# Layer 1 MoE of an attention and MoE chain in 22 full chunks of hidden rows, with the gates applied ahead of the down product

## The edit

Layer 1's call of `moe` is replaced by a function of its own, `joined_moe`. The 16 x 176 = 2816 hidden rows are cut into 22 chunks of 128 rows that pay no heed to where an expert ends. The gates are transposed to rows, split in high and low parts, and a selector matmul (32 rows, 256 columns) gives, for each chunk, each hidden row the gate of its expert, for all tokens. VectorE multiplies the hidden values by them, and all chunks add up in one PSUM bank for each half of the tokens. In the down product, the high hidden values meet the high and the low weights in one matmul of 512 columns, whose two halves are added at the end; the low hidden values meet the high weights in one of 256 columns. The high and low parts of the weights are now the two halves of one tensor. Gate and up are made 4 chunks ahead. GpSimd makes the low parts of the hidden values, and VectorE those of pieces 5 and 8 and of all from 9 on. The gates are needed before the first down product, and are now computed before the first hidden values on VectorE. On the host, the weights are packed in the new order.

```diff
-    c.wh = c.sb("moe_wh", [P, ring], F32R)
-    c.wl = c.sb("moe_wl", [P, ring], F32R)
+    c.whl = c.sb("moe_whl", [P, 2, ring], F32R)
+    c.wh, c.wl = c.whl[:, 0, :], c.whl[:, 1, :]
...
-    c.rings = {"L0": MoeWeights(c, "L0", 8, 2), "L1": MoeWeights(c, "L1", 24, 5),
+    c.rings = {"L0": MoeWeights(c, "L0", 8, 2), "L1": MoeWeights(c, "L1", 22, 5),
...
+    late.append((c.gate_sel[:], d["c_gate_sel"]))
...
+def joined_moe(c, name, inp, E, TOP, after):
+    nc = c.nc
+    ring = c.rings[name]
+    U = ring.pieces
+    LOOK, NEXT = 4, 2
+    SG, HF, SETS, GU = 4, 6, 3, 4
+    DVE_FIRST, POOL_FIRST, DVE_LAST = (5,), (6, 7), (8,)
+    following = NextAttention(c, after)
+    late = range(inp.ready, B)
...
+        parts = sb("parts", [P, B, 2 * E], F32R)
+        rows = sb("rows", [2 * E, T], F32R)
+        sel = sb("sel", [2 * E, U * P], F32R)
+        sg = [sb(f"sg{p}", [P, T]) for p in range(SG)]
+        hf = [sb(f"hf{p}", [P, T]) for p in range(HF)]
+        hh = [sb(f"hh{p}", [P, T], F32R) for p in range(SETS)]
+        hl = [sb(f"hl{p}", [P, T], F32R) for p in range(SETS)]
+        psGU = [ps(f"psGU{p}", [P, 2, T]) for p in range(GU)]
+        psY = [ps(f"psY{t}", [P, 2, DM]) for t in range(B)]
+        psKV = [ps(f"psKV{b}", [P, 2, DM]) for b in range(B)]
+        turned = [psGU[GU - B + b][:, 0, :] for b in range(B)]
+        logits = [psY[b][:, 0, 0:E] for b in range(B)]
+        gates = [psKV[b][:, 0, :] for b in range(B)]
...
+                def gate_up(u):
+                    pe.wait_ge(ring.s_hi, u + 1)
+                    pe.wait_ge(ring.s_lo, u + 1)
+                    wait(pe, s_h, u - GU + 1)
+                    bank = psGU[u % GU]
+                    parts_ = [(k, a, b) for a, b in ((c.wh, xh), (c.wl, xh), (c.wh, xl)) for k in range(KC)]
+                    order = [(half, j) for half in range(2) for j in range(3 * KC)]
+                    if u == 0:
+                        pe.wait_ge(inp.s_xh, B)
+                        order = [(half, j) for js in (range(2 * KC), range(2 * KC, 3 * KC)) for half in range(2) for j in js]
+                    for n, (half, j) in enumerate(order):
+                        if u == 0 and n == 4 * KC:
+                            pe.wait_ge(inp.s_xl, B)
+                        k, a, b = parts_[j]
+                        last = mm(bank[:, half, :], unit_w(a, u, (half * KC + k) * P, P), b[:, k, :],
+                                  start=n == 0 if u == 0 else j == 0, stop=j == len(parts_) - 1, skip_group_check=u == 0)
+                    last.then_inc(s_u, 1)
+                def turn_gates():
+                    pe.wait_ge(s_cw, 1)
+                    pe.wait_ge(s_lc, 1)
+                    for b in range(B):
+                        last = nc.tensor.transpose(psY[0][0:2 * E, 0, b * P:(b + 1) * P], parts[:, b, :].bitcast(F32), c.ident[:])
+                    last.then_inc(s_ct, 1)
+                def spread_gates(u):
+                    pe.wait_ge(s_rows, 1)
+                    if u == 0:
+                        pe.wait_ge(s_sel, 1)
+                    wait(pe, following.s_vc, min(u + 1, B))
+                    wait(pe, s_hs, u - 1)
+                    mm(gates[u % 2], sel[:, u * P:(u + 1) * P], rows[:], start=True, stop=True).then_inc(s_g, 1)
+                def down(u):
+                    if u == 0:
+                        pe.wait_ge(s_lc, B)
+                    pe.wait_ge(s_hh, u + 1)
+                    pe.wait_ge(s_hl, u + 1)
+                    o = ring.columns(u).start + 2 * KC * P
+                    for t in range(B):
+                        at = slice(t * P, (t + 1) * P)
+                        mm(psY[t][:], hh[u % SETS][:, at], c.whl[:, :, o:o + DM], start=u == 0, stop=u == U - 1, skip_group_check=True)
+                        last = mm(psY[t][:, 0, :], hl[u % SETS][:, at], c.whl[:, 0, o:o + DM], start=False, stop=u == U - 1,
+                                  skip_group_check=True)
+                        if u == U - 1:
+                            last.then_inc(s_end, 1)
+                    if u < U - 1:
+                        last.then_inc(s_y, 1)
+                gate_up(0)
+                route()
+                gate_up(1)
+                gate_up(2)
+                following.pe_K(pe, psKV[1], 1)
+                for b in range(B):
+                    following.pe_V(pe, psKV[b], b)
+                turn_gates()
+                gate_up(3)
+                for u in range(NEXT):
+                    spread_gates(u)
+                for u in range(U):
+                    if u + LOOK < U:
+                        gate_up(u + LOOK)
+                    if u + NEXT < U:
+                        spread_gates(u + NEXT)
+                    down(u)
+                c.pe_keep_clock(psGU[U % GU][:].rearrange("p b d -> p (b d)"), 5)
+            @block.vector
+            def _(dve):
...
+                def low(j):
+                    wait(dve, ring.s_lo, j)
+                    ring.low(dve, v, j)
+                def hidden(u):
+                    wait(dve, s_u, u + 1)
+                    wait(dve, s_sg, u + 1)
+                    wait(dve, s_hl, u - HF + 1)
+                    v.tensor_tensor(hf[u % HF][:], sg[u % SG][:], psGU[u % GU][:, 1, :], ALU.mult).then_inc(s_h, 1)
+                def gated(u):
+                    wait(dve, s_g, u + 1)
+                    wait(dve, s_h, u + 1)
+                    a = hf[u % HF][:]
+                    v.tensor_tensor(a, a, gates[u % 2], ALU.mult).then_inc(s_hs, 1)
...
+                for j in DVE_FIRST:
+                    low(j)
+                dve.wait_ge(s_lc, B)
+                link(v.tensor_reduce(col[:], lg[:], AX.X, ALU.max))
+                v.tensor_tensor(tmp[:], lg[:], bc(col[:], 2, E), ALU.subtract).then_inc(s_d, 1)
+                dve.wait_ge(s_e, 1)
+                link(v.tensor_reduce(col[:], key[:], AX.X, ALU.add))
+                link(v.reciprocal(col[:], col[:]))
+                link(v.tensor_tensor(val[:], key[:], bc(col[:], 2, E), ALU.mult))
+                ranks(val)
+                link(v.tensor_tensor(cw[:], val[:], rank[:], ALU.mult))
+                link(v.tensor_copy(parts[:, :, 0:E], cw[:]))
+                v.tensor_tensor(parts[:, :, E:], cw[:], parts[:, :, 0:E].bitcast(F32), ALU.subtract).then_inc(s_cw, 1)
+                for u in range(LOOK - 1):
+                    hidden(u)
+                gated(0)
+                hidden(LOOK - 1)
+                gated(1)
+                for j in DVE_LAST:
+                    low(j)
+                for u in range(U):
+                    if u + LOOK < U:
+                        hidden(u + LOOK)
+                    if u + NEXT < U:
+                        gated(u + NEXT)
+                    if 9 <= u + 7 < U:
+                        low(u + 7)
+                    if u == 3:
+                        rt.dve_reduce(dve)
+                    if u == 5:
+                        rt.dve_fill(dve)
+                for t in range(B):
+                    dve.wait_ge(s_end, t + 1)
+                    xb = c.x[:, t, :]
+                    link(v.tensor_tensor(xb, xb, psY[t][:, 1, :], ALU.add))
+                    v.tensor_tensor(xb, xb, psY[t][:, 0, :], ALU.add).then_inc(s_x, 1)
...
+                nc.gpsimd.tensor_copy(sel[:].rearrange("p (g i) -> p g i", i=16), bc(c.gate_sel[:], 2, 16)).then_inc(s_sel, 1)
+                for j in POOL_FIRST:
+                    pool.wait_ge(ring.s_lo, j)
+                    ring.pool_low(pool, j)
+                def low(u):
+                    pool.wait_ge(s_hh, u + 1)
+                    wait(pool, s_y, u - SETS + 1)
+                    nc.gpsimd.tensor_tensor(hl[u % SETS][:], hf[u % HF][:], hh[u % SETS][:].bitcast(F32),
+                                            ALU.subtract).then_inc(s_hl, 1)
+                for u in range(NEXT):
+                    low(u)
+                for u in range(U):
+                    if u + NEXT < U:
+                        low(u + NEXT)
+                    if u in (8, 10):
+                        kr.pool_rotate(pool, (u - 8) // 2)
+                    if u in (12, 14):
+                        following.sh.pool_ones(pool, (u - 12) // 2)
...
+                ring.act_high(act, 5)
+                following.act_K(act, psKV[0], 0)
+                for b in range(B):
+                    act.wait_ge(s_lg, b + 1)
+                    nc.scalar.copy(lg[:, b, :], logits[b]).then_inc(s_lc, 1)
+                act.wait_ge(s_d, 1)
+                nc.scalar.activation(key[:], tmp[:], ACT.Exp).then_inc(s_e, 1)
+                def silu(u):
+                    act.wait_ge(s_u, u + 1)
+                    wait(act, s_h, u - SG + 1)
+                    nc.scalar.activation(sg[u % SG][:], psGU[u % GU][:, 0, :], ACT.Silu).then_inc(s_sg, 1)
+                def high(u):
+                    act.wait_ge(s_hs, u + 1)
+                    wait(act, s_y, u - SETS + 1)
```

(161 more changed lines are left out.)

## What the kernel has to compute

```python
B, S, D = (2, 256, 256)
MOE_D = 176
E = 16
K = 6
...
logits = h @ gate_w.T
scores = jax.nn.softmax(logits.astype(jnp.float32), axis=-1)
topk_w, topk_idx = jax.lax.top_k(scores, K)
cw = jnp.zeros((T, E), jnp.float32)
cw = cw.at[jnp.arange(T)[:, None], topk_idx].add(topk_w)
y = jnp.zeros((T, d), x.dtype)
for e in range(E):
    g = h @ w_gate[e].T
    u = h @ w_up[e].T
    out = jax.nn.silu(g) * u @ w_down[e].T
    y = y + cw[:, e:e + 1].astype(x.dtype) * out
```

## Baseline

| what | value |
|---|---|
| median of 3 runs | 362.75 us |
| lowest and highest | 347.67 and 363.34 us |
| the profiled execution: time | 347.67 us |
| the profiled execution: span of its slowest core | 345.5 us |
| granted TensorE clock, all cores | 0.998 to 1.0 |
| TensorE busy in the span | 309.9 us (90%) |
| VectorE busy in the span | 258.6 us (75%) |
| ScalarE busy in the span | 176.5 us (51%) |
| GpSimd busy in the span | 174.3 us (50%) |

### Profiler output for the unedited kernel

The page is one execution under the profiler, slowest core; times in us unless marked ns, Lnnn a source line. Parts: engine busy times, 40 slices in busy tenths (PEclk is TensorE's granted clock), DMA queues, the critical chain, the costliest instruction groups (busy, mean ns, idle before and its releaser), DMA issues. The chain is left out here.

```text
span 345.5 us, 7110 instructions; the slowest of 8 cores (342.4 to 345.5 us)
## 1 busy us (share of the span) xinstructions
PE 309.9 (90%) x2506; PEld 245.6 (71%) x2506; DVE 258.6 (75%) x568; ACT 176.5 (51%) x390; POOL 174.3 (50%) x177
## 2 busy tenths in 40 slices
PE   5898899989979988989898989789989899899994
PEld 2576799986778746749798879456665566479994
DVE  3667888893599589965599995666788767469986
ACT  1566677652554557727756534125452355445631
POOL 1299705370453469011425965589724750166850
PEclk9999999999999999999999999999999999999999
DMA  7868603465000192016154000380000000360000
GB/s 181 257 193 233 164 2 86 189 139 145 1 0 3 28 278 121 3 46 230 28 206 157 25 2 0 118 294 2 3 3 0 2 2 2 105 257 5 1 2 30
DMA packets 12094, 30.60 MB, mean 89 GB/s; under 512 B 4118, under 2 KB 7963, under 8 KB 10140
## 3 DMA queue, kind: packets, MB, share of 16 engines
q1 hardware_dynamic: 12060, 30.16, 28.2%
HBM read 29.89 MB, written 0.26 MB: 87 GB/s over the span
## 5 line engine op out<-in xcount | busy, mean ns | idle before, releaser
L129 DVE TENSOR_TENSOR moe_wl<-moe_raw,moe_wh 128x768 fp32r<-128x768 f32 x39 | 42.9, 1106 | 8.0 <-ACT moe_wh L121 8.0
L121 ACT CAST moe_wh<-moe_raw 128x768 fp32r<-128x768 f32 x47 | 39.1, 839 | 6.3 <-PE L1moe_psY L2474 6.3
L2398 POOL TENSOR_TENSOR L1moe_hl<-L1moe_hf,L1moe_hh 128x256 fp32r<-128x256 f32 (+1 forms) x24 | 20.3, 844 | 30.9 <-ACT L1moe_hh L2777 30.3
L1528 ACT ACTIVATE L_pT<-L_psE 128x1024 f32<-128x1024 f32 x20 | 20.5, 1025 | 27.6 <-PE L_psE L1492 27.6
L1507 DVE TENSOR_REDUCE L_mxp<-L_psS 128x8 f32<-128x1024 f32 (+2 forms) x24 | 24.7, 1041 | 6.1 <-PE L_psS L1483 5.9
L547 POOL TENSOR_TENSOR moe_wl<-moe_raw,moe_wh 128x1024 fp32r<-128x1024 f32 x9 | 21.5, 2384 | 9.9 <-ACT moe_wh L537 9.2
L2458 PE MATMUL L1moe_psGU<-L1in_xh,moe_wh 128*128 128x256 f32 (+1 forms) x96 | 20.0, 290 | 4.2 <-issue 2.7
L537 POOL CAST moe_wh<-moe_raw 128x1024 fp32r<-128x1024 f32 x9 | 11.7, 1309 | 19.7 <-PE l_psY L704 19.7
L129 POOL TENSOR_TENSOR moe_wl<-moe_raw,moe_wh 128x768 fp32r<-128x768 f32 x10 | 18.5, 1847 | 2.8 <-DVE L3moe_hl L2398 2.5
L2458 PE MATMUL L1moe_psGU<-L1in_xh,moe_wl 128*128 128x256 f32 (+1 forms) x96 | 19.1, 280 | 0.0
L2458 PE MATMUL L1moe_psGU<-L1in_xl,moe_wh 128*128 128x256 f32 (+1 forms) x96 | 18.9, 280 | 0.0
(11 more groups left out here) (485 smaller groups left out, 1045.1 us busy)
## 6 DMA issues: line engine op xcount, KB each, us to landing
moe_raw<-in_L_pack SPq DMA_DIRECT2D x15, 1152.0 KB, 8.5
moe_raw<-in_L_attn SPq DMA_DIRECT2D x12, 512.0 KB, 6.3
moe_raw<-in_L_pack SPq DMA_DIRECT2D x2, 768.0 KB, 5.0
x<-in_x SPq DMA_DIRECT2D x1, 256.0 KB, 3.2
w_L1q<-in_L_xattn_Wq SPq DMA_DIRECT2D x1, 256.0 KB
w_L1d<-in_L_xattn_Wkv_dca SPq DMA_DIRECT2D x1, 256.0 KB
w_L1o<-in_L_xattn_Wo SPq DMA_DIRECT2D x1, 256.0 KB
w_L2q<-in_L_xattn_Wq SPq DMA_DIRECT2D x1, 256.0 KB
```

What stands on the lines that cost most here:

```text
L121: copy(self.c.wh[:, s], self.c.raw[:, s]).then_inc(self.s_hi, 1)
L129: ops.tensor_tensor(self.c.wl[:, s], self.c.raw[:, s], self.c.wh[:, s].bitcast(F32), ALU.subtract).then_inc(self.s_lo, 1)
L1528: nc.scalar.activation(pT[m % 2][:], psE[:], ACT.Exp, scale=SCALE).then_inc(s_ex, 1)
L2398: ops.tensor_tensor(hl[u % SETS][ch][0:rows, :], hf[m % NB][0:rows, :], hh[u % SETS][ch][0:rows, :].bitcast(F32), ALU.subtract).then_inc(s ...
```

## A guess before measuring

TensorE was taken to bound the layer 1 MoE: its work falls 2 us, idle from 8 to about 4 us, closing adds save half a microsecond. That sums to 6 to 7 us off 347.67 us: 341 us, range 335 to 357 us.

## Timing with the edit

New time over old: 1.0162, so slower.

| | before | after |
|---|---|---|
| median of all executions | 356.45 us (14) | 353.63 us (12) |
| lowest | 347.26 us | 351.19 us |
| ratio of undisturbed executions, 95% interval | 1 | 1.0162 [1.0117, 1.0207] |
| span of the slowest core, profiled execution | 345.5 us | 352.8 us |

The medians over all executions mix in executions of the kernel before that a slower state of the chip disturbed, so the ratio of the undisturbed ones is the result: the change made the kernel 1.6% slower, about 5.6 us.

A forecast was written before the change was run, and what follows sets the result against it.

The forecast's parts named there:

- slower by over 2%: Whole kernel's time: the outcome class of more than 2% slower, chance 0.07, against faster by over 2% 0.48, within 2% 0.45.
- The 22 selector matmuls: Layer 1 MoE on TensorE: the added matmuls that spread the gates give back 2.6 us of the saved work.
- The start: Start of the MoE stage: 1 to 2 us of waiting, as the gate chain must end before the gates are turned.
- strongest way to the slow side: MoE stage: VectorE, slowed beside GpSimd, exceeds 2.25 us per chunk, late gates delay down; stage 4 us longer, 352 us.
- TensorE stays the bound, and lookahead keeps it fed: MoE chunks: VectorE needs 2.0 us against TensorE's 2.25 us, so TensorE bounds; four chunks of lookahead keep it supplied.
- The idle time before: TensorE in the MoE stage: about 8 us idle, mostly waits for weight parts and hidden values, falling to about 4 us.
- The waits behind GpSimd's key rotations: Two key rotations on GpSimd: 2 to 3 us of waiting, since low hidden values queue behind them.
- The 512-column matmul: Down product on TensorE: 0.23 us for 512 columns, estimated as twice 256; down becomes 15.4 us, 1.8 us less.
- The sum itself: Whole kernel: all terms together take 6 to 7 us off 347.67 us, giving 341 us.

## Looking back

### Why the prediction was wrong

The prediction was 341 us, 6 to 7 us faster, with slower by over 2% given 0.07; the kernel became 1.6% slower. Two costs that it did not see made up the difference, and they are the main cause of the outcome: gaps in TensorE's work around each selector matmul (the one that gives each hidden row the gate of its expert), and short VectorE instructions held up by GpSimd at the start of the stage, for which TensorE waited and then in part ran at half clock. With the selector matmul on 128 rows alone the kernel took 346.8 us (ratio to before 0.998). With GpSimd's early work held back alone it took 345.8 us (0.996). With both it took 341.6 us (0.982), against a ratio of 1.016 for the change as made: the two together are worth 11.8 us.

1. **The 22 selector matmuls were put at 2.6 us, 0.12 us each. This step failed.** One among matmuls of 128 rows costs 0.49 us; with 21 sets of gaps (the first two stand together) that is 22 x 0.12 + 21 x 0.37 = 10.4 us. It uses 32 rows of the array, its neighbours use 128, and gaps of 0.09 us ahead of it, 0.19 us behind it and 0.09 us one matmul later come with the change of shape. Padded with zeros to 128 rows, the same matmul costs 0.12 us and a chunk of hidden rows falls from 2.62 to 2.23 us. The Trainium skill, "TensorEngine Tiling (Array Packing)", Key Properties, says that "Changing tiling mode (not just tile) drains the TensorE". By that rule such a matmul pays at both of its sides, and the trace agrees: 0.37 us of gaps for one in and one out, and at both sides the weight load starts only with its matmul instead of one matmul ahead. The gaps also say why TensorE's work rose: 24 matmuls fewer in gate and up save 2.9 us and the down product some 2 us, less than the 7.8 us of gaps alone. The trace of the kernel before had such a gap: the first 48-row matmul of a pair starts 0.21 us after the last one of 128 rows (168.04 to 168.25 us), not 0.12 us, and the prediction did not price it.

2. **The start was put at 1 to 2 us of waiting, for the gates. This step failed, as a size and as a mechanism.** On the core at full clock TensorE waited 2.1 us for the second normalised input, 0.9 us for a key copy and 1.9 us for the split gates, 4.9 us in all. The first and the last come from GpSimd. That the 1.9 us lie in the range forecast for the gates is luck: with GpSimd out of the way that wait is gone, and only the 0.9 us stay. A TENSOR_SCALAR of 0.41 us lasted 2.59 us beside GpSimd's 2.52 us cast of the selector, and two instructions of 0.18 us lasted 1.55 and 1.67 us beside its low parts of two weight pieces. With the GpSimd work moved behind them they took 0.41, 0.18 and 0.18 us, and the chain of VectorE instructions that makes the gates 4.1 us instead of 7.0 us. The Trainium skill, "SBUF — State Buffer", section "Who interferes with whom", describes the pair of ports that VectorE, in the two-port modes that casts and TENSOR_SCALARs can enter, shares with GpSimd as an exclusive lock: whichever starts first has it "for the whole instruction; the other **fully blocks**". The trace agrees: the first ends with the cast (155.8 and 155.6 us), and the two others last until a weight part ends (164.3 and 166.2 us). The TENSOR_TENSOR between them started together with the second weight part, at 164.36 us, and kept its 0.19 us. The prediction's strongest way to the slow side was late gates together with a VectorE that GpSimd slows in each chunk, 352 us. The late gates came; the slow chunks did not, as VectorE was busy for only 5.3 to 6.4 of every 8 us from 182 to 214 us. That 352 us lie close to the 353.6 us measured is luck.

3. **TensorE's clock had no place in the sum.** Behind the wait for the second normalised input six of the eight cores were granted 0.61 to 0.74 of full clock from 155 to 160 us. While TensorE waited for the gates, cores 0 and 1 fell to 0.50 of full clock (1.2 GHz) and stayed there up to about 176 us. The slowest core's stage took 69.0 us; the core that kept its full clock took 63.5 us. With GpSimd's early work held back, all eight cores ran this part at full clock. So part of the 7.2 us that this gained is clock; how much of it was not measured apart. With the selector matmul on 128 rows alone, in the execution profiled, no core was below full clock behind the wait for the gates, so part of those 6.4 us is probably clock too.

4. **TensorE stays the bound, and lookahead keeps it fed: right.** Behind the start, TensorE of the slowest core was busy 8.00 us in every 8 us from 182 to 214 us. The idle time before did go; it was filled by gaps that count as busy.

5. **The waits behind GpSimd's key rotations were put at 2 to 3 us: too high.** In the kernel after TensorE waits 0.2 us in all for low hidden values, as a 2.62 us chunk hides the rest. With both costs taken away it waits 2.5 us in four places, but only two of them, 0.80 and 0.58 us, are behind the rotations. One of 0.85 us is at the end of the stage, where the last chunk's hidden values have no other matmuls to hide behind; the prediction had no such term.

6. **The 512-column matmul was put at 0.23 us: right.** It takes 0.24 us. Taken apart in two of 256 columns it left the time as it was (ratio 1.0135 instead of 1.0162, with intervals that overlap), so joining high and low weights gains TensorE nothing.

7. **The sum itself** comes out once the two costs are taken away: 341.6 us against 341 us forecast, with the stage at 56.6 us, 5.4 us under before. That run has other starts and other waits than were forecast, so this is agreement in the total, in part by luck, and not in each term.

### What to carry to other kernels

Price a matmul by the spacing to its neighbours when it has another number of rows than they have: here 0.12 us of work cost 0.49 us, and zeros up to 128 rows made it cheap again. A busy share of 100% does not show such gaps; count matmuls in a window (54 in 8 us with the gaps, 61 to 64 without them). When a short chain on VectorE decides when TensorE can go on, look at what GpSimd runs at that moment, and hold it back with a wait if it has slack: an instruction of 0.2 us can take as long as GpSimd's whole one, and a TensorE that idles meanwhile may come back at half clock.

### What the runs showed of the hardware that was not expected

- GpSimd's own speed depends on VectorE too: the same key product of 128x256 (L2300) took 1.52 us before and 0.74 us after. VectorE was busy for 7.7 of 8 us beside it before (196 to 204 us) and for 5.3 of 8 us after (198 to 206 us); that this is the reason was not tested.
- Under the same program and with the same wait for the gates, core 1 fell to half clock and core 7 did not (0.50 and 1.00 in the stretch from 168 to 176 us). Behind the earlier wait for the second normalised input six cores had fallen (0.61 to 0.74 from 155 to 160 us), core 1 among them; five of these did not fall behind the gates, and core 0, which fell there, had kept 1.00 behind the earlier wait. What decides between them is left open.
